# An embedding tower on one core: where the split of a pair of batch tiles stands, how the last two tiles are packed, and the pitch of some id runs

## The edit

The split of pair i-2 moves from the 16th to the 14th select chunk of pair i. In the last tile's steps the split of pair 6 and its hidden1 move behind more of the products of tile 14. Tiles 14 and 15 are packed into a view of a free slot of `vecs`, by SyncE and GpSimd, with semaphores for each chunk, and the last pair is split and multiplied chunk by chunk. The id runs of the third triple of tables get a pitch of 260 numbers instead of 256 from the third pair on. In the beginning VectorE builds the first one-hot tiles ahead of the table splits, and TensorE waits for each table by itself.

```diff
-FAST_STEPS = BATCH // COLS * len(STEPS)
+FAST_STEPS = len(SELECTIONS)
 SELECTIONS += [(i, q) for i in range(2, BATCH // COLS) for q in range(len(STEPS))]
...
-LAST_BY_SP, LAST_BY_ACT, LAST_BY_POOL = (0, 1, 4, 5), (2, 3, 10, 11), (6, 7, 8, 9)
+LAST_BY_SP, LAST_BY_POOL = (0, 1, 4, 5, 6, 7), (2, 3, 8, 9, 10, 11)
...
     if t == TILES - 1:
-        before = {1: [("split", i - 1), ("hidden1", i - 1, 0), ("hidden1", i - 1, 1)],
-                  2: [("hidden1", i - 1, 2), ("hidden1", i - 1, 3)]}.get(g, [])
-        after = {0: [("hidden2", i - 2, 1), ("out", i - 2)], 2: [("hidden2", i - 1, 0)],
-                 3: [("hidden2", i - 1, 1), ("out", i - 1)]}.get(g, [])
+        before = {3: [("hidden1", i - 1, 0), ("hidden1", i - 1, 1)]}.get(g, [])
+        after = {0: [("hidden2", i - 2, 1)], 1: [("out", i - 2)], 2: [("split", i - 1)]}.get(g, [])
     elif second and i >= 1:
-        before = {3: [("split", i - 1), ("hidden1", i - 1, 0)]}.get(g, [])
+        before = {3: [("hidden1", i - 1, 0)]}.get(g, [])
...
-    out = [("table", k) for k in range(3)] + [("lead",)]
+    out = [("lead",)] + [("table", k) for k in range(3)]
...
-        out += weave(chunks_of(i, 0) + chunks_of(i, 1), {4 * g + 4: clump(2 * i - 1, g) for g in range(NGROUPS)})
+        clumps = {4 * g + 4: clump(2 * i - 1, g) for g in range(NGROUPS)}
+        clumps[14] = [("split", i - 2)]
+        out += weave(chunks_of(i, 0) + chunks_of(i, 1), clumps)
...
-    out += [("split", PAIRS - 1)]
-    out += [("hidden1", PAIRS - 1, c) for c in range(HC1)] + [("hidden2", PAIRS - 1, c) for c in range(HC2)]
-    return out + [("out", PAIRS - 1)]
+    out += [("hidden1", last - 1, 2), ("hidden1", last - 1, 3), ("hidden2", last - 1, 0), ("last_split", 0)]
+    out += [("hidden2", last - 1, 1), ("last_split", 1), ("out", last - 1), ("last_hidden1", 0), ("last_split", 2)]
+    out += [("last_hidden1", 1), ("last_hidden1", 2)] + [("hidden2", last, c) for c in range(HC2)]
+    return out + [("out", last)]
...
-            pitch = COLS if u < FAST_STEPS else SPREAD_PITCH
+            pitch = COLS if u < FAST_STEPS or SELECTIONS[u][1] != 2 else SPREAD_PITCH
...
+                if t >= TILES - 2:
+                    for n in LAST_BY_SP:
+                        pack_part(sp, t, n).then_inc(s_last[PLACED[n][0]], 16)
+                    return
                 if t >= 2 and t % 2 == 0:
                     sp.wait_ge(s_packed_lo, t // 2)
-                for n in range(len(PLACED)) if t < TILES - 1 else LAST_BY_SP:
+                for n in range(len(PLACED)):
...
+            for t in (TILES - 2, TILES - 1):
+                pool.wait_ge(s_g_act, 2 * t + 2)
+                pool.wait_ge(s_g_dve, 2 * t + 2)
+                for n in LAST_BY_POOL:
+                    pack_part(pool, t, n).then_inc(s_last_pool[PLACED[n][0]], 16)
...
-                    if i == 0:
-                        pe.wait_ge(s_hi, STEP_AT[q] + len(features))
-                        pe.wait_ge(s_lo, STEP_AT[q] + len(features))
...
+                    if i == 0 and c == 0:
+                        pe.wait_ge(s_lo, STEP_AT[q] + j + 1)
...
+            def last_hidden1(k):
+
+                pe.wait_ge(s_packed_lo, PAIRS + k)
+                for c in range(HC1):
+                    last = pair_products(mlp_bank(use_of(PAIRS - 1, c)), k, c, False, k == NPAIRCHUNKS - 1)
...
+            def last_split(k):
+                for who, done in ((LAST_BY_SP, s_last), (LAST_BY_POOL, s_last_pool)):
+                    count = sum(PLACED[n][0] == k for n in who)
+                    if count:
+                        act.wait_ge(done[k], 2 * 16 * count)
+                if k == 0:
+                    act.wait_ge(s_mlp, use_of(PAIRS - 2, HC1 - 1) + 1)
+                rows = CHUNK_SIZES[k]
+                store(packed_hi[0:rows, k, :], packed_last[0:rows, k, :]).then_inc(s_packed_hi, 1)
```

More of the change, by code:

```diff
@@ L149, in plan @@
         out += clump(TILES - 1, g)
-    out += [("dense", PAIRS - 1)] + [step for g in range(NGROUPS) for step in products_of(TILES - 1, g)]
-    out += [("split", PAIRS - 1)]
-    out += [("hidden1", PAIRS - 1, c) for c in range(HC1)] + [("hidden2", PAIRS - 1, c) for c in range(HC2)]
-    return out + [("out", PAIRS - 1)]
+    last = PAIRS - 1
+    out += [("dense", last)] + [step for g in range(NGROUPS) for step in products_of(TILES - 1, g)]
+    out += [("hidden1", last - 1, 2), ("hidden1", last - 1, 3), ("hidden2", last - 1, 0), ("last_split", 0)]
+    out += [("hidden2", last - 1, 1), ("last_split", 1), ("out", last - 1), ("last_hidden1", 0), ("last_split", 2)]
+    out += [("last_hidden1", 1), ("last_hidden1", 2)] + [("hidden2", last, c) for c in range(HC2)]
+    return out + [("out", last)]
 PLAN = plan()
@@ L215, in dlrm_tower @@
             .rearrange("p (k n) -> p k n", n=H1)
+        packed_last = vecs[:, (TILES - 3) % VEC_SLOTS, :, :].rearrange("p b n -> p (b n)")[:, 0:NPAIRCHUNKS * COLS] \
+            .rearrange("p (k b) -> p k b", k=NPAIRCHUNKS)
         w1_tail = packed[:, 0:H1 // COLS, :].rearrange("p c b -> p (c b)")
@@ L234, in dlrm_tower @@
         s_pack = [sem(f"s_pack{s}") for s in range(2)]
-        s_pack_act, s_pack_pool = sem("s_pack_act"), sem("s_pack_pool")
+        s_last = [sem(f"s_last{k}") for k in range(NPAIRCHUNKS)]
+        s_last_pool = [sem(f"s_last_pool{k}") for k in range(NPAIRCHUNKS)]
         s_packed_hi, s_packed_lo = sem("s_packed_hi"), sem("s_packed_lo")
@@ L273, in pack_part @@
             s = t % 2
-            return engine.dma_start(packed[row:row + (n1 - n0) * (m1 - m0), k, s * P:(s + 1) * P],
+            to = packed if t < TILES - 2 else packed_last
+            return engine.dma_start(to[row:row + (n1 - n0) * (m1 - m0), k, s * P:(s + 1) * P],
                                     products(t)[n0:n1, m0 - 1:m1 - 1, :])
@@ L419, in last_dense, with pair_products @@
                     dense_part(unit, c)
+            def pair_products(dst, k, c, start, stop):
+                rows = CHUNK_SIZES[k]
+                for n, (w, x) in enumerate(((w1_hi, packed_hi), (w1_lo, packed_hi), (w1_hi, packed_lo))):
+                    last = nc.tensor.matmul(dst[:, 0:COLS], w[0:rows, k, c * P:(c + 1) * P], x[0:rows, k, :],
+                                            start=start and n == 0, stop=stop and n == 2)
+                return last
             def hidden1_part(unit, c):
                 use = use_of(unit, c)
-                dst = mlp_bank(use)[:, 0:COLS]
                 if c == 0:
@@ L428, in hidden1_part @@
                     pe.wait_ge(s_packed_lo, unit + 1)
-                if 0 < use < LAST_USES:
+                if use > 0:
                     pe.wait_ge(s_m_act, use)
[L431 to L438, removed]
+                for k in range(NPAIRCHUNKS):
+                    pair_products(mlp_bank(use), k, c, k == 0, False)
+                dense_part(unit, c).then_inc(s_mlp, 1)
+            def last_hidden1(k):
+                pe.wait_ge(s_packed_lo, PAIRS + k)
+                for c in range(HC1):
+                    last = pair_products(mlp_bank(use_of(PAIRS - 1, c)), k, c, False, k == NPAIRCHUNKS - 1)
+                    if k == NPAIRCHUNKS - 1:
+                        last.then_inc(s_mlp, 1)
             def hidden2_part(unit, c):
@@ L476, in _ @@
                     hidden1_part(*step[1:])
+                elif step[0] == "last_hidden1":
+                    last_hidden1(*step[1:])
                 elif step[0] == "hidden2":
@@ L535, in store_products @@
                 last.then_inc(s_g_act, 1)
[L537 to L542, removed]
-            def split(unit):
[L545 to L552, removed]
+            def split(unit):
+                for s in range(2):
+                    act.wait_ge(s_pack[s], PACK * (unit + 1))
                 if unit > 0:
@@ L589, in _ @@
                     split(*step[1:])
+                elif step[0] == "last_split":
+                    last_split(*step[1:])
                 elif step[0] == "hidden1":
                     hidden_part(*step[1:])
+                elif step == ("last_hidden1", NPAIRCHUNKS - 1):
+                    for k in range(HC1):
+                        hidden_part(PAIRS - 1, k)
                 elif step[0] == "hidden2":
@@ L642, in split, with last_split @@
                 last.then_inc(s_packed_lo, 1)
+            def last_split(k):
+                rows = CHUNK_SIZES[k]
+                dve.wait_ge(s_packed_hi, PAIRS + k)
+                nc.vector.tensor_tensor(packed_lo[0:rows, k, :], packed_last[0:rows, k, :],
+                                        packed_hi[0:rows, k, :].bitcast(f32), ALU.subtract).then_inc(s_packed_lo, 1)
             def split_weights():
```

## The computation

```python
def _L0_rec_ref(dense_proj, sparse_embs):
    all_vecs = jnp.concatenate([dense_proj[:, None, :], sparse_embs], axis=1)      # (2048, 27, 128)
    interactions = jnp.einsum('bnd,bmd->bnm', all_vecs, all_vecs)
    rows, cols = np.triu_indices(27, k=1)
    return jnp.concatenate([dense_proj, interactions[:, rows, cols]], axis=1)      # (2048, 479)

e = jnp.stack([tbl_0[ids[:, 0]], ..., tbl_25[ids[:, 25]]], axis=1)
z = _L0_rec_ref(r_dense_proj, e)
h = jnp.concatenate([z, r_dense_proj], axis=1)                                     # (2048, 607)
h = jnp.maximum(h @ W_top1 + b_top1, 0.0)                                          # 512
h = jnp.maximum(h @ W_top2 + b_top2, 0.0)                                          # 256
y = h @ W_top3
```

## Baseline

| | before |
|---|---|
| median of 3 runs | 420.44 us (419.95 to 421.02) |
| the profiled execution's own time | 418.72 us |
| its span | 416.9 us |
| TensorE matmul busy | 351.0 us (84%) |
| VectorE busy | 202.9 us (49%) |
| ScalarE busy | 201.6 us (48%) |
| GpSimd busy | 262.9 us (63%) |
| TensorE busy from 345 to 357 us | 11.14 us of 12, granted clock 1.00 |
| from 357 to 370 us | 5.29 us of 13, granted clock 0.71 |
| from 370 to 385 us | 13.87 us of 15, granted clock 0.79 |
| from 385 to 396 us | 8.04 us of 11, granted clock 1.00 |
| from 396 to 404 us | 0.25 us of 8, granted clock 0.54 |
| from 404 to 417 us | 10.22 us of 13, granted clock 0.89 |

### Its profile

One profiled execution on the slowest core, in us unless ns is written; L12 is line 12 of the kernel. 1 busy time (PEld: TensorE's weight loads), 2 busy tenths in 40 slices (PEclk: granted clock), 3 DMA queues, 4 the chain that ended last, 5 costly groups with the idle time before them and its releaser, 6 DMA issues.

```text
span 416.9 us, 13994 instructions
## 1 busy us (share of the span) xinstructions
PE 351.0 (84%) x6208; PEld 319.4 (77%) x6208; DVE 202.9 (49%) x374; ACT 201.6 (48%) x348; POOL 262.9 (63%) x268
## 2 busy tenths in 40 slices
PE   0488999696999988998999998998999899659727
PEld 0487888596989977897979887897889798547526
DVE  1698987256445654554445734556355543111310
ACT  2338545734555555453473554555463366415312
POOL 5777777777777777777777777777777750000020
PEclk9999999989999999998999999999999999859959
DMA  7999533342234333342233323432434220000010
GB/s 201 234 230 307 177 98 105 97 108 77 65 93 108 105 75 100 102 111 65 78 107 88 112 69 96 109 103 68 107 97 114 66 63 6 18 3 2 21 21 1
DMA packets 23556, 39.63 MB, mean 95 GB/s; under 512 B 6374, under 2 KB 14562, under 8 KB 23496
## 3 DMA queue, kind: packets, MB, share of 16 engines
q0 software_dynamic: 8320, 16.82, 15.6%
q1 hardware_dynamic: 10772, 12.19, 11.8%
q10 hardware_dynamic: 4404, 9.74, 7.8%
HBM read 35.61 MB, written 0.01 MB: 85 GB/s over the span
## 4 chain that ended last, share of the span: by engine, by line
PE 71%; DVE 11%; DMA 6%; SPq 4%; ACT 4%; issue 2%; ACTq 1%; another core or an unknown queue 1%; DVEq 0%
PE bank_s L374 34%; PE bank_g L405 10%; PE bank_m L433 8%; PE bank_t L389 6%; PE bank_m L451 5%; DVE onehot L621 4%; SPq L274 4%; PE bank_m L413 3%; DMA products<-in_tbl 2%; DMA spread<-in_ids_select 2%; DVE products L632 2%; DVE packed_lo L640 2%; DVE lo L607 2%; ACT vecs L485 2%; PE bank_s L433 1%
## 5 line engine op out<-in xcount | busy, mean ns | idle before, releaser
L347 POOL DMA_INDIRECT gathered<-in_tbl,ids_all x256 | 259.7, 1014 | 79.8 <-issue 77.1
L374 PE MATMUL bank_s<-onehot,hi 125*128 125x256 f32 x656 | 174.1, 302 | 29.1 <-DVE onehot L621 29.0
L621 DVE TENSOR_SCALAR onehot<-spread,row 125x768 fp32r<-125x768 int32 (+1 forms) x272 | 143.6, 554 | 89.9 <-PE bank_s L374 80.5
L374 PE MATMUL bank_s<-onehot,lo 125*128 125x256 f32 x656 | 164.1, 286 | 0.0
L374 PEld LDWEIGHTS bank_s<-onehot,hi 125*128 125x128 f32 x656 | 127.5, 194 | 36.0 <-issue 18.2
L374 PEld LDWEIGHTS bank_s<-onehot,lo 125*128 125x128 f32 x656 | 127.9, 195 | 0.3
L485 ACT ACTIVATE vecs<-bank_t 128x512 f32<-128x512 f32 x64 | 77.9, 1218 | 42.5 <-PE bank_t L389 40.7
L632 DVE COPY products<-bank_g 26x416 f32<-26x416 f32 x64 | 37.7, 589 | 79.6 <-PE bank_g L405 76.6
L561 ACT ACTIVATE hidden<-bank_m,small 128x256 f32<-128x256 f32 x42 | 19.9, 475 | 85.2 <-PE bank_m L413 72.3
L405 PEld LDWEIGHTS bank_g<-vecs 128*26 128x26 f32 x4096 | 44.7, 104 | 15.4 <-issue 14.0
L405 PE MATMUL bank_g<-vecs 128*26 128x26 f32 x4096 | 53.7, 192 | 2.1 <-issue 1.4
(11 more groups left out here) (42 smaller groups left out, 168.5 us busy)
## 6 DMA issues: line engine op xcount, KB each, us to landing
spread<-in_ids_select ACTq DMA_DIRECT2D x22, 384.0 KB
gathered<-in_tbl,ids_all POOLq DMA_INDIRECT x256
products<-in_tbl SPq DMA_DIRECT2D x9, 448.0 KB
dense<-in_dense_t SPq DMA_DIRECT2D x8, 128.0 KB, 3.8
spread<-in_ids_select ACTq DMA_DIRECT2D x8, 128.0 KB
packed<-products SPq DMA_DIRECT2D x16, 64.0 KB
spread<-in_ids_select SPq DMA_DIRECT2D x2, 384.0 KB
products<-in_w_pairs SPq DMA_DIRECT2D x1, 768.0 KB, 5.1
```

The costliest lines, as they stand in the source:

```text
L347: pool.indirect_dma_start(out=gathered[:, t % 2, SLOT_OF_GROUP[g] + j, :], out_offset=None, in_=tables[f - 1][:, :], in_offset=bass.Indire ...
L374: last = nc.tensor.matmul(dst[:, at:at + COLS], part[0:SEL_P, c * D:(c + 1) * D], onehot[0:SEL_P, number % HOT_SLOTS, j * COLS:(j + 1) * C ...
L621: nc.vector.tensor_scalar(onehot[0:SEL_P, number % HOT_SLOTS, 0:n * COLS].rearrange("p (k b) -> p k b", k=n), ids_of(u, SEL_P), rows[0:SEL ...
```

## Measured

The edit saved 4.1% of the run time.

The change made the kernel faster. The median of four executions after it is 406.4 us (401.44 to 410.23) against 420.19 us before. The ratio to the kernel before is 0.9593, with a 95% interval from 0.9506 to 0.968, which is 17.1 us of 420.19. It is taken over executions within 1.5% of the fastest of each kernel and so leaves out two of the four after (408.89 and 410.23 us), the profiled one among them.

A forecast was written before the change was run, and what follows sets the result against it. The prediction took TensorE to bound the selection, and packing and waiting, not arithmetic, the last 60 us. Its terms, 8 + 15 + 0.5 - 1.5 = 22 us off, gave 398.5 us, with a range of 392.5 to 405 us.

The forecast's parts named there:

- TensorE's waits for the split, 8 of 10.4 us to go: Selection: six waits of hidden1 for VectorE's low part, 10.4 us; the split two chunks earlier removes about 8.
- a part would come back as waits for one-hot tiles: Selection: part of the saved split waits returns as TensorE waiting for one-hot tiles, which already cost 8.4 us.
- Padding, 1.5 us off: Padded id runs: no gain seen on the path; one-hot tiles may get slower than 624 ns, 1.5 us lost.
- The last stretch, 15 us shorter: Last 60 us: tile 14's packing issues from near 379 us; last hidden1 ends near 395 instead of 409.7 us.
- while TensorE finishes pair 6: Last 60 us: the last chunk is packed, landed and split near 390 us, as TensorE completes pair 6.
- The new beginning, 0.5 us: First 40 us: early one-hot tiles may give 0.5 us; loads bound that stretch anyway.
- The way to end slower: Padded tiles starve TensorE, 48 x 0.4 us, and GpSimd's late packing costs 5 us: about 422 us; chance of slower 0.02.

## Looking back

### Why the prediction held in direction and missed some of its sizes

The measured gain comes from two parts of the change that about add up: VectorE's and ScalarE's split of a pair is issued two select chunks earlier, so that TensorE waits less for it, and the last steps are reordered so that the packing of the last two tiles no longer ends the chain. With the split two chunks earlier as the only change, the kernel took 409.53 us against 419.69, and with the new last steps alone 410.99; both together, without the rest, took 403.36 against 419.12. The padded id runs took a part of it back: without them the selection of the kernel after took 287.2 us instead of 290.2. Its median was 400.21 us instead of 406.4, but more than half of that difference stands in the last stretch, which padding doesn't touch, and goes with less low clock there (time in which TensorE's granted clock was 0.50, counted in the last stretch): 10 us instead of 20.

I forecast 398.5 us, between 392.5 and 405. The ratio of 0.9593 puts the kernel at 403.1 us, inside; the median of all four executions, 406.4, lies above the upper end. That the selection came out near my sum was luck in part: I had it 8 - 1.5 = 6.5 us shorter, it got 7.8 us shorter, and both terms were too small. Point by point:

- **TensorE's waits for the split, 8 of 10.4 us to go.** The mechanism was right and the size too small for this part alone: with only the early split the waits fell from 10.4 to 2.2 us and the selection from 298.0 to 286.0 us. Some 2 of these 12.0 us fit two spells of low clock that followed old waits (one after a 1.72 us wait, at a granted clock of 0.66 over 195 to 200 us) and are gone. The time itself fell by 10.2 us, as the beginning of that trace was 3.5 us longer. I had thought a part would come back as waits for one-hot tiles; those fell too, from 8.4 to 6.9 us.
- **Padding, 1.5 us off.** This term was too small. Padded tiles took about 0.94 us instead of 0.62; one of them stands ahead of every split. With the two parts that carry the gain, padding made the selection 3.4 us longer in the pair measured side by side, and about 5 us in the mean of three traces each. So in the whole change the waits for the split stayed at 4.7 us instead of 2.2, and the selection got 7.8 us shorter instead of 12.0. I knew of the possible slowing and looked only for what it would do to TensorE's waits for one-hot tiles, not for what stood behind it on VectorE.
- **The last stretch, 15 us shorter.** I took the stretch for packing and waiting, not arithmetic, and had the last hidden1 end 15 us earlier, because the last rows would be packed by about 390 us "while TensorE finishes pair 6". The packing half came out nearly as said: tile 14's packing began 22.3 us after tile 13's first DMA, where I had 22.6, and its last issue ended 34.3 us after it, where I had about 31. The step that failed is the other half: that TensorE would be through with pair 6 by then. It was through 42.4 us after tile 13's first DMA, where I had the last rows ready at 33.6, and the last hidden1 ended at 46.9 where I had 38.6. So TensorE's own work bounded the stretch, and it ran at the lower of its levels (1.2 GHz, granted clock 0.50) for some 20 us of it. The stretch was 54.0 us against 60.5, only 6.5 shorter. With TensorE's two waits there filled with 50 useless matmuls the clock stayed at 1.00, the last hidden1 ended at 40.2 us, and the stretch took 47.3 us, 13.2 shorter than before. With the new last steps alone it took 50.8 us, with 14 us of low clock.
- **The new beginning, 0.5 us.** Not shown. The three traces with it reached the split of the layer weights at 61.4, 61.7 and 62.9 us, the five without it at 58.3, 58.8, 60.5, 61.8 and 62.1. In all of them a load of id runs that VectorE waits for lands between 40.0 and 43.1 us, and the beginning is late where it lands late. Whether the new beginning delays that load by 1 or 2 us stays open.
- **The way to end slower.** I had named slow padded tiles that starve TensorE at 0.4 us a chunk, and late packing. The padded tiles did get 0.3 us slower each, but most of it was hidden, since VectorE was busy 160 of the 270 us from 75 to 345 us, and GpSimd's packing never ended a wait in the chain.

The Trainium skill ("VectorE: DVE Perf Modes", section "What auto-detection actually checks") says that a one-source operation on 32-bit numbers in SBUF runs two numbers a cycle only if the outermost dimensions (those of one element left out) of source and destination are both even or equal. With a pitch of 260 the source is three runs of 256, and the destination is 768 numbers without a gap. If it counts as one run of 768, which no view shows, the tile falls to one number a cycle by that rule. The traces agree: 0.94 to 1.01 us against 0.62.

The Trainium skill ("TensorE: Matmul & The Clock Gate", section "HAM oscillation — how this bites in real kernels") prices low clock at half of its duration. By it, 20 us of low clock would be an estimate of 10 us. The traces show less, 6.7 us between 20 us and none. TensorE had no work in some 3 of the 20 us, and its groups did not all take twice as long: nine matmuls of hidden1 took 2.29 us inside a spell and 1.34 us outside, eight of hidden2 3.80 and 2.01 us. The relus between them took 0.47 us either way.

### What to carry to other kernels

When a step is issued earlier on one engine, look at what now stands directly ahead of it there: the early split brought 12.0 us alone and 7.8 with one slower tile in front of it. In a stretch where TensorE waits, cost its work at both levels of its clock before summing, because a shorter chain may put the low clock over work where it lay over waits before: here the low clock went from 24 to 20 us, but the part of it in which TensorE had work went from some 10 to some 17 us. And undo a part whose purpose the profile doesn't show: here, that was the padding.

### What the runs showed of the hardware

A change of four numbers in the pitch of an int32 operand, from three runs of 256 without a gap to three with one, made VectorE's compare take 0.94 to 1.01 us instead of 0.62.

One program differed from execution to execution on a single core, and its time went with the mean granted clock. The four executions after the change:

| time | span | mean granted clock |
|---|---|---|
| 401.44 us | 399.6 us | 0.982 |
| 403.92 us | 402.1 us | 0.973 |
| 408.89 us | 407.1 us | 0.962 |
| 410.23 us | 408.4 us | 0.954 |

With the waits of the last stretch filled, four executions lay between 401.0 and 405.23 us, at 0.982 to 0.996. The clock is not all of it: of the kernel with the early split and the new last steps alone, two executions at 0.961 and 0.962 took 400.69 and 406.31 us. The same last steps had low clock for 10 to 24 us in five traces without the filling. In the kernel before the clock fell after an idle time of TensorE as short as 1.72 us, in work that was otherwise close together; four more waits for the split, of 1.72 and 1.81 us, were not followed by a fall.
